# Final combination of a two-layer gated block: which engine adds the second expert's rows

## The diff under test

The number of pieces whose addition GpSimd does goes from three to zero. GpSimd's loop becomes empty; VectorE does the addition of every piece, after its own scale-and-adds of that piece and after waiting for ScalarE's scaling of it; SyncE waits for VectorE before each store. The tiles, loads, stores and sizes are the same.

```diff
         PIECES = (Piece(0, 4, att.y0, 48), Piece(4, 8, att.y1, 48), Piece(8, 11, att.y2, 48), Piece(11, 14, att.y3, 48),
                   Piece(14, NT, fin.last, 32))
-        POOL_PIECES = len(PIECES) - 2
+        POOL_PIECES = 0
 
         def add_second(tensor_tensor, piece, done):
             t = slice(piece.first, piece.end)
```

## The program it belongs to

```python
logits = xf @ Wr + br
topv, _ = lax.top_k(logits, TOPK)                 # TOPK = 2
weights = jax.nn.softmax(jnp.where(logits >= topv[:, 1:2], logits, -jnp.inf), axis=-1)
expert_out = jnp.einsum('eth,ehd->etd', h, W2) + b2[:, None, :]
out = jnp.einsum('etd,te->td', expert_out, weights)
x = x + jnp.tanh(g_ffn[1]) * out
```

## Where the time went without the edit

| | |
|---|---|
| time, median of 3 (lowest to highest) | 430.13 us (429.3 to 430.39) |
| profiled execution, its time | 429.56 us |
| profiled execution, its span | 427.6 us |
| PE busy | 330.3 us (77%) |
| DVE busy | 266.1 us (62%) |
| ACT busy | 198.7 us (46%) |
| POOL busy | 207.6 us (49%) |

### Its profile

How to read it: one execution, slowest core, us unless ns; L and a number is a source line. 1 busy time by engine, 2 the same in 40 slices (tenths; PEclk the granted TensorE clock), 3 DMA queues, 4 the chain that set the end, 5 groups by cost and what they waited for, 6 DMA issues and landing times.

```text
span 427.6 us, 9252 instructions
## 1 busy us (share of the span) xinstructions
PE 330.3 (77%) x3034; PEld 278.3 (65%) x3035; DVE 266.1 (62%) x695; ACT 198.7 (46%) x538; POOL 207.6 (49%) x218
## 2 busy tenths in 40 slices
PE   1879999965799999538999999941599888888600
PEld 1546888753799999516667676630499877778500
DVE  2488999967355555257877777558566555554434
ACT  3565777636133323227777777726043322233122
POOL 1244787751667774421122222102477777777712
PEclk9996999976699999957999999975589999999955
DMA  6793000010111110096000000000011111111162
GB/s 185 295 375 97 14 19 21 19 33 0 43 38 51 43 49 32 32 319 173 2 15 14 15 15 14 15 26 1 18 51 51 49 55 49 53 51 49 51 193 110
DMA packets 19350, 29.27 MB, mean 68 GB/s; under 512 B 4349, under 2 KB 11313, under 8 KB 19185
## 3 DMA queue, kind: packets, MB, share of 16 engines
q1 hardware_dynamic: 14625, 19.60, 14.2%
q0 software_dynamic: 3968, 8.13, 6.0%
q10 hardware_dynamic: 720, 1.05, 0.7%
HBM read 21.56 MB, written 7.21 MB: 67 GB/s over the span
## 4 chain that ended last, share of the span: by engine, by line
PE 55%; POOL 13%; DVE 9%; ACT 8%; issue 8%; DMA 5%; SPq 0%; DVEq 0%; ACTq 0%
PE ps L1142 13%; PE ps L1152 7%; POOL y_scratch L1092 6%; POOL xg L1085 6%; PE ps L633 5%; PE ps L654 4%; PE ps L847 3%; PE ps L817 3%; PE ps L852 2%; PE ps L602 2%; PE ps L837 2%; PE ps L1065 2%; ACT probs_t L775 2%; DMA y_scratch<-y_out,ids_put 1%; PE ps L333 1%
## 5 line engine op out<-in xcount | busy, mean ns | idle before, releaser
L1142 PE MATMUL ps<-xg_t,score_mat 128*128 128x128 f32 x680 | 92.5, 287 | 0.2
L1142 PEld LDWEIGHTS ps<-xg_t,score_mat 128*128 128x128 f32 x680 | 85.4, 201 | 1.6 <-issue 0.8
L1092 POOL DMA_INDIRECT y_scratch<-y_out,ids_put x62 | 63.8, 1029 | 29.7 <-DVE y_out L1221 16.6
L1085 POOL DMA_INDIRECT xg<-xn_scratch,ids_get x62 | 61.2, 987 | 30.2 <-issue 16.7
L1152 PE MATMUL ps<-w_down,work 128*128 x496 | 65.2, 275 | 0.1
L1152 PEld LDWEIGHTS ps<-w_down,work 128*128 128x128 f32 x496 | 60.2, 192 | 0.3 <-issue 0.3
L1167 ACT COPY xg_t<-ps 128x128 f32<-128x128 f32 x62 | 16.4, 265 | 79.2 <-PE ps L1132 79.2
L1198 DVE COPY score_mat<-shared 128x512 f32 (+1 forms) x62 | 33.3, 540 | 18.2 <-issue 12.0
L1213 DVE TENSOR_TENSOR work<-ps,b_up 128x512 f32<-128x512 f32 x39 | 26.9, 690 | 24.3 <-PE ps L1142 24.0
L802 POOL TENSOR_SCALAR xn<-base,mv,rs 128x128 f32<-128x128 f32 x16 | 12.9, 806 | 59.6 <-ACT rs L792 59.6
L1132 PE MATMUL ps<-k_sb,xg 128*128 128x128 f32 x62 | 19.6, 316 | 18.5 <-DMA xg<-xn_scratch,ids_get 16.9
(11 more groups left out here) (194 smaller groups left out, 646.5 us busy)
## 6 DMA issues: line engine op xcount, KB each, us to landing
shared<-in_w SPq DMA_DIRECT2D x1, 4096.0 KB, 18.1
xn_scratch<-xo SPq DMA_DIRECT2D x32, 64.0 KB, 1.7
shared<-in_w SPq DMA_DIRECT2D x1, 2048.0 KB, 10.1
base<-y_scratch SPq DMA_DIRECT2D x6, 256.0 KB, 4.5
res<-in_x SPq DMA_DIRECT2D x1, 1024.0 KB, 7.7
xg<-xn_scratch,ids_get POOLq DMA_INDIRECT x62, 2.5
y_scratch<-y_out,ids_put POOLq DMA_INDIRECT x62, 2.3
wkv_sb<-in_wkv SPq DMA_DIRECT2D x1, 512.0 KB, 4.3
```

The lines of the kernel that those rows point to most:

```text
L1085: pool.indirect_dma_start(xg[:, t % RING, :], None, xn_dram, bass.IndirectOffsetOnAxis(ap=ids_get[:, t:t + 1].bitcast(U32), axis=0)).then_ ...
L1092: pool.indirect_dma_start(y_dram, bass.IndirectOffsetOnAxis(ap=ids_put[:, j:j + 1].bitcast(U32), axis=0), y_out[:, j % RING, :], None).the ...
L1142: last = nc.tensor.matmul(bank[:, c % 4 * P:(c % 4 + 1) * P], w_slot[:, q, c * P:(c + 1) * P], xg_t[:, q, :], start=True, stop=True)
```

## A guess before measuring

The prediction took VectorE's last addition to set the end: starting at 414.6 instead of 414.75 us, minus 2.6 us of stalls, plus 1.96 us of additions, it ends at 421.0 instead of 421.78 us; forecast 429.3 us (428.4 to 430.3).

## Timing with the edit

Change in run time: -1.0%.

| | before | after |
|---|---|---|
| time, median of 6 each | 429.02 us (427.62 to 430.39) | 424.43 us (422.69 to 426.32) |
| profiled execution, time and span | 429.56 and 427.6 us | 426.32 and 424.5 us |

The ratio is 0.9895 (95% interval 0.9864 to 0.9926): the kernel became 4.5 us faster (1.05% of 429.02), where 0.8 us was forecast. The profiled execution of after is the slowest of its six, which matters where its waits are read.

What follows compares the result with a forecast made beforehand.

Steps and rivals of the forecast that it cites:

- the sum: End of the kernel, VectorE's last addition: 414.6 + (421.78 - 414.75) - 2.6 + 1.96 = 421.0 us, against 421.78.
- The step that failed: End of the kernel: VectorE's last addition, at 421.78 us, sets the end; only last store and program end follow.
- The stalls: VectorE's scale-and-adds beside GpSimd's three additions: VectorE seems unable to use memory meanwhile; about 2.6 us lost, which the change removes.
- The sum for VectorE: VectorE after the last scattered rows: 2.6 us of stalls removed, 1.96 us of additions added; last store leaves 0.8 us earlier.
- added work: Three additions moved from GpSimd to VectorE: 0.70 + 0.70 + 0.56 = 1.96 us.
- the new order of waits: VectorE's waits for ScalarE's scaling: ScalarE is ahead for every later piece, so no gap should open.
- The rival in the prediction: VectorE's stalls come from simultaneous transfers and stay; VectorE carries 1.96 us more, starts 0.15 us sooner: about 431.9 us.

## Review

### Why the prediction missed the size of the gain

The prediction said 429.3 us (428.4 to 430.3), and gave a chance of 0.77 to a change within 0.3% and 0.15 to a faster kernel; the kernel took 424.43 us against 429.02 us, ratio 0.9895 (0.9864 to 0.9926). Of the 4.9 us between forecast and time, 1.1 us is the starting point: the forecast started from 430.13 us, a median of three executions, and the median of six is 429.02 us.

**The main cause was not in the sum.** The end of the program waits until every engine has drained. GpSimd's drain ended 7.6 us after GpSimd's last work, in the kernel before as after its last indirect transfer in the changed one. Before, GpSimd's third addition ended at 419.80 us, so the drain ended at 427.4 us, when SyncE, with all stores landed, had been ready since 423.9 us: 3.5 us in which the core waited for nothing else. With no additions on GpSimd the drain ran from its last scatter on and was over at 413.2 us, under the loads. A kernel with all additions on VectorE, in which GpSimd merely waited for the third of them before it left, took 427.69 us, and one in which it also cleared one column took 427.46 us (ratio 0.9986, 0.9962 to 1.0011). The drain's place is thus worth 0.9895 against 0.9986, some 3.9 us of the 4.5. The plain medians differ by 3.0 to 3.3 us, but they were taken beside different medians of before (429.02 and 428.34 us). The traces show 3.5 us in the kernel before and 3.3 us in the two with GpSimd late.

**The step that failed** was the first: "Its last addition ends at 421.78 us, and only the last store and the end of the program follow", and with it the sum that carried a gain at the last addition over to the end unchanged. The 5.8 us behind the last addition were taken as a fixed tail. The last store took 2.1 us of them (421.78 to 423.9 us), the wait for GpSimd's drain 3.5 us and the meeting of the engines 0.2 us. The drain lies on a path that runs past VectorE: third addition on GpSimd, drain, end. The chain of waits ended at the last addition, since drains are not counted as busy; the gap between its end (421.78 us) and the span's (427.6 us) was the sign, and no transfer moved anything after 424 us.

**The stalls were read rightly.** The prediction said that VectorE's scale-and-add stands still while GpSimd adds. With GpSimd's additions gone, the longest scale-and-add fell from 1350 to 353 ns; with one addition left on GpSimd it was 1328 ns; and the transfers were at 0.90 of their engines in the stretch in which VectorE's own addition took 0.69 us, so they are not the cause. In the kernel before, the first four scale-and-adds, ahead of GpSimd's first addition, had already run without a stall at a DMA share of 0.92. By the Trainium skill, "SBUF — State Buffer", section "Who interferes with whom", a VectorE instruction with two inputs in SBUF contends with a GpSimd instruction that reads SBUF, and the second to issue blocks until the first finishes; the scale-and-add has two such inputs. The traces agree: in the kernel before, the one that took 1.34 us began 0.07 us behind GpSimd's first addition (414.75 against 414.68 us) and ended 0.15 us behind its end (416.09 against 415.94 us).

**The sum for VectorE held too, but for small things.** It gave 0.8 us from removed stalls (2.6 us) against added work (1.96 us; 0.69 + 0.69 + 0.56 measured). From the issue of the loads to the moment when all stores had landed, the kernel before took 14.9 us, and both kernels with all additions on VectorE and GpSimd late took 14.0 us: 0.9 us less. Their times can't show this part, since there GpSimd's drain set the end. The prediction also said that the new order of waits should open no gap; in these two traces VectorE waited 0.21 us for ScalarE before its third addition, as ScalarE had waited 0.8 to 0.9 us for the piece's load. Drain and stalls together, 3.5 + 0.9 = 4.4 us, an estimate from these traces, come close to the 4.5 us measured. The profiled execution of the changed kernel can't show the 0.9 us, since VectorE waited 3.07 us there for the second piece's data. Why that landed late stays open. GpSimd's drain ran under the loads in this trace alone, so no run here shows whether the two are connected; but this execution is the longest of the six, and with such a delay in each the stretch from the loads to the end of the span would be 17.5 us, as in this trace, against 18.6 us in the trace before, a gain of only 1.1 us.

**The rival in the prediction**, that the stalls come from the transfers and stay (431.9 us), was wrong: they went away with GpSimd's additions, and with one addition put back on GpSimd one of them came back.

### What to carry to other kernels

Look at what follows the last busy instruction: where the span goes on for microseconds after the last store has landed, list the drains at the block's end and see which engine came last. If it is GpSimd, what matters is when it is finished and not how much it does: here one addition early was as good as none (ratios to the kernel before 0.9912 and 0.9895, with overlapping intervals), and a mere wait at the end cost about as much as three additions. Where VectorE is busy with instructions of two inputs in SBUF, an addition of 1.26 us on GpSimd saved it 0.69 us and stalled it 1.0 us.

### What the runs showed of the hardware that was not expected

GpSimd's drain took 7.6 us from its last work in five traces, whether that was an indirect transfer, an addition or a clearing of one column; with only a wait before it, it took 7,578 ns by itself. In these traces the other engines' drains at the end of the block took 8 to 353 ns, the longest and the shortest on ScalarE. Nor does every drain of GpSimd take that long: at the program's start, behind four clearings of one column, it took 168 to 174 ns in all six traces. The drains of GpSimd and SyncE there, in the trace before:

```profile
L1647 SPq DRAIN  x1: 7/7/7, 0.3 to 0.3; - x1
...
L1647 POOLq DRAIN  x1: 173/173/173, 0.3 to 0.3; - x1
```

What GpSimd does in these 7.6 us at the end no run here shows, nor whether a program in which it has issued no indirect transfer would need them.
